# A second copy of the edge masks in PSUM, read by the spread of a graph convolution

## What was changed

The two PSUM banks of the second layer's result become one for the result and one for four mask buffers. Each mask of a convolution pass is computed a second time, into PSUM, and the spread reads it there; the sums on TensorE still read the mask in SBUF. With one result bank, the group matmuls wait for the copy of the pair before.

```diff
@@ edge_pass, phase
+        twinned = sems[28]
@@ edge_pass, vector
                     if edge_matrices:
-                        dve.wait_ge(masked, n + 1)
+                        V.tensor_tensor(m.mask_ps[h], meta(n, 0).unsqueeze(2).broadcast_to([P, TC, WN]),
+                                        m.node1[:, :].unsqueeze(1).broadcast_to([P, TC, WN]),
+                                        ALU.is_equal).then_inc(twinned, 1)
+                        dve.wait_ge(twinned, n + 1)
...
                                 m.xs[h].rearrange("s (t i) -> s t i", i=D)[:, tiles, :].unsqueeze(3)
                                 .broadcast_to([P, TS, D, WN]),
-                                m.mask[h][:, tiles, :].unsqueeze(2).broadcast_to([P, TS, D, WN]),
+                                m.mask_ps[h][:, tiles, :].unsqueeze(2).broadcast_to([P, TS, D, WN]),
                                 ALU.mult).then_inc(made, 1)
@@ edge_pass, tensor, group
-                pe.wait_ge(pj_sb, n)
-                out = m.ps_pj[h // 2]
+                pe.wait_ge(pj_sb, n + 3)
+                out = m.ps_pj
@@ edge_pass, scalar, copy_groups
-                nc.scalar.activation(m.pj[h // 2], m.ps_pj[h // 2], copy).then_inc(pj_sb, 2)
+                nc.scalar.activation(m.pj[h // 2], m.ps_pj, copy).then_inc(pj_sb, 2)
@@ build
-        m.ps_pj = [banks_p[:, h, 0:2 * TC * WN] for h in range(2)]
+        m.ps_pj = banks_p[:, 0, 0:2 * TC * WN]
+        m.mask_ps = [banks_p[:, 1, h * TC * WN:(h + 1) * TC * WN].rearrange("p (t n) -> p t n", n=WN) for h in range(L)]
```

More of the change, by code:

```diff
@@ L577, in edge_pass @@
                "eh_a", "eh_b", "eh_c", "eh_d", "st_a", "st_b", "st_c", "st_d", "masked", "made", "summed",
-               "g_done", "g_sb", "s_sb", "grouped", "pj_sb", "folded", "out_sb", "held_sp", "held_pool") as (
+               "g_done", "g_sb", "s_sb", "grouped", "pj_sb", "folded", "out_sb", "held_sp", "held_pool", "twinned") as (
             block, *sems):
```

## The computation

```python
eh = relu(e_feat @ en1_w.T + en1_b)                 # 200000 x 128
w_e = (eh @ en2_w.T + en2_b).reshape(-1, D, D)      # a matrix per edge
for _ in range(6):
    msg = einsum('ei,eio->eo', out[src], w_e)
    agg = segment_sum(msg, dst, num_segments=n_nodes) + conv_bias
    h = _gru_cell(relu(agg), h, ...)
    out = h
```

## Baseline

| | |
|---|---|
| time, median of 3 runs | 38849.65 us (38769.77 to 38882.64) |
| profiled execution: its own time | 39039.98 us |
| profiled execution: span of the trace | 39038.2 us |
| busy, share of the span: PE / DVE / ACT / POOL | 53% / 26% / 26% / 67% |
| L610 POOL, gathers | x21824, 24314.5 us, mean 1114 ns |
| L662 DVE, spreads | x2976, 6754.0 us, mean 2292 ns |
| L647 DVE, masks | x2728, 785.0 us, mean 288 ns |
| L771 ACT, copy of the second layer's result | x744, 285.1 us, mean 383 ns |

### Its profile

The page is one execution under the profiler, slowest core; times in us unless marked ns, Lnnn a source line. Parts: engine busy times, 40 slices in busy tenths (PEclk is TensorE's granted clock), DMA queues, the critical chain, the costliest instruction groups (busy, mean ns, idle before and its releaser), DMA issues. The chain is left out here.

```text
span 39038.2 us, 465905 instructions
## 1 busy us (share of the span) xinstructions
PE 20669.9 (53%) x139128; PEld 10107.9 (26%) x139128; DVE 10237.0 (26%) x14422; ACT 10042.7 (26%) x27640; POOL 26300.2 (67%) x23430
## 2 busy tenths in 40 slices
PE   5555001001001788888788888888888885001001
PEld 3333000000000333333333333333333432000000
DVE  7653000000000333333333333333333332000000
ACT  0013000000000444344344434434443442000000
POOL 6862665665665777677677767768776875665665
PEclk8778555555555899899899999989999997555555
DMA  2124114114114222422422332242242224114114
GB/s 60 23 59 138 13 13 16 13 13 16 13 13 15 53 53 51 48 53 54 47 53 54 51 49 53 53 48 54 54 49 50 54 53 34 13 13 16 13 13 16
DMA packets 2058079, 1520.36 MB, mean 39 GB/s; under 512 B 1419487, under 2 KB 1801927, under 8 KB 2054464
## 3 DMA queue, kind: packets, MB, share of 16 engines
q0 software_dynamic: 749568, 390.42, 16.6%
q1 hardware_dynamic: 878380, 953.21, 8.6%
q10 hardware_dynamic: 430032, 175.29, 1.7%
HBM read 1250.48 MB, written 253.52 MB: 39 GB/s over the span
## 5 line engine op out<-in xcount | busy, mean ns | idle before, releaser
L610 POOL DMA_INDIRECT sb_xs<-node_rows,sb_idx x21824 | 24314.5, 1114 | 11876.5 <-issue 6453.1
L699 PE MATMUL banks<-sb_spread,sb_eh_sb 128*128 128x512 f32 x23808 | 11755.8, 640 | 2062.3 <-issue 960.6
L662 DVE TENSOR_TENSOR sb_spread<-sb_xs,sb_mask 128x2048 f32<-128x2048 f32 x2976 | 6754.0, 2292 | 12139.3 <-DMA sb_xs<-node_rows,sb_idx 5941.1
L762 ACT ACTIVATE sb_g<-banks 128x512 f32<-128x512 f32 x11904 | 6715.1, 600 | 3363.7 <-PE banks L699 2484.6
L699 PEld LDWEIGHTS banks<-sb_spread,sb_eh_sb 128*128 128x128 f32 x23808 | 4537.4, 201 | 8116.0 <-issue 6369.7
L756 ACT ACTIVATE sb_s<-banks_s 32x32 f32<-32x32 f32 x10912 | 2048.2, 188 | 15423.1 <-remote 11096.5
L730 PE MATMUL banks_s<-sb_fold,sb_s 128*128 128x32 f32 x1984 | 626.0, 409 | 9961.2 <-ACT sb_s L756 8482.1
L647 DVE TENSOR_TENSOR sb_mask<-sb_meta_t,sb_node 128x128 f32<-128x128 f32 x2728 | 785.0, 288 | 13766.8 <-remote 9642.3
L712 PE MATMUL banks_p<-sb_g,sb_en 128*32 128x256 f32 x47616 | 3587.4, 386 | 538.8 <-issue 461.9
L730 PEld LDWEIGHTS banks_s<-sb_fold,sb_s 128*128 128x128 f32 x1984 | 497.4, 311 | 10062.4 <-issue 9904.5
L271 POOL DMA_INDIRECT slots<-sb_rows,sb_slot_u x1600 | 1985.0, 1241 | 699.7 <-issue 689.0
(11 more groups left out here) (182 smaller groups left out, 9507.2 us busy)
## 6 DMA issues: line engine op xcount, KB each, us to landing
sb_eh_sb<-eh SPq DMA_DIRECT2D x1488, 512.0 KB
sb_xs<-node_rows,sb_idx POOLq DMA_INDIRECT x21824
eh<-sb_eh_sb ACTq DMA_DIRECT2D x248, 512.0 KB, 3.3
sb_idx<-sb_src_t SPq DMA_DIRECT2D x2728, 4.0 KB
parts<-sb_part ACTq DMA_DIRECT2D x2728, 16.0 KB
sb_g<-parts SPq DMA_DIRECT2D x44, 992.0 KB
slots<-sb_zeros SPq DMA_DIRECT2D x16, 2294.0 KB, 45.8
sb_rowin<-slots SPq DMA_DIRECT2D x248, 148.0 KB, 3.3
```

Source lines behind the costliest of these rows:

```text
L610: nc.gpsimd.indirect_dma_start(m.xs[h][:, t * D:(t + 1) * D], None, m.node_dram, bass.IndirectOffsetOnAxis(ap=m.idx[h][:, t:t + 1], axis=0 ...
L662: V.tensor_tensor(m.spread[q], m.xs[h].rearrange("s (t i) -> s t i", i=D)[:, tiles, :].unsqueeze(3) .broadcast_to([P, TS, D, WN]), m.mask[ ...
L699: mm(m.ps_g[:, t % 4, :], m.eh[h][:, t * K:(t + 1) * K], m.spread[t // TS][:, t % TS, :, :], start=True, stop=True).then_inc(g_done, 1)
L762: nc.scalar.activation(m.g[h // 2][:, :, (h % 2) * TC + t, :], m.ps_g[:, t % 4, :].rearrange("k (i n) -> k i n", n=WN), copy).then_inc(g_s ...
```

## A guess before measuring

GpSimd's gather issue was taken to bound the convolution passes at 12.64 us per batch. With 11.2 us after the change, 1.44 us over 1,488 batches saves 2,140 us, giving 36,700 us; range 35,800 to 37,500 us.

## On the chip

New time over old: 1.047, so slower.

| | before | after |
|---|---|---|
| time, median of 8 runs each | 38880.39 us | 40708.14 us (40674.06 to 40723.7) |
| ratio to before, 95% interval | | 1.047 (1.0459 to 1.0482) |
| profiled execution: its own time, span | (above) | 40715.53 us, 40713.8 us |
| busy share PE / DVE / ACT / POOL | (above) | 53% / 26% / 25% / 56% |

The account below looks back on a forecast made before the run.

Parts of the forecast that it names:

- the spread of two SBUF inputs locks GpSimd out: Convolution passes: a gather issued under a spread with two SBUF inputs took 2.37 us.
- reading one input from PSUM ends this: Spread: a VectorE instruction with one PSUM input does not hold GpSimd back; a scatter after one took 1.18 us.
- gathers fall to about 0.95 us: Convolution passes: gathers fall from 1.257 us to about 0.95 us, taking 2.5 us per batch from the bound.
- The spread kept its speed: Spread on VectorE: an input in PSUM does not slow it, 692 ns for 512 columns.
- The second mask: Convolution passes: computing the mask again costs some 0.29 us per batch, on an engine with slack.
- The single result bank: Group matmuls: the copy they now wait for comes two batches before them, so the added cost is little.
- the one from GpSimd's freed time to the batch: Convolution passes: POOL would need 9.95 us per batch, and 11.2 us was taken, saving 1.44 us per batch.
- TensorE 7.3 us for its outer products: Convolution passes: PE needs 7.3 us for a batch's outer products when fed; groups and sums come on top.
- The rival that the prediction gave for a slower end: Every long VectorE instruction locks GpSimd, so the second mask adds about 0.15 us per batch: 39,070 us; chance of slower 0.04.
- gathers that land late: Passes without spreading: 11.66 us per batch although POOL works for 9.95, because they wait for gathers to land.

## Review

### Why the prediction failed: TensorE was taken as it ran beside slower gathers

The kernel became 4.7% slower (1.0459 to 1.0482) where 5.5% less time was forecast.

What held. The prediction said that the spread of two SBUF inputs locks GpSimd out, that reading one input from PSUM ends this, and that gathers fall to about 0.95 us. They fell from 1.26 us in the convolution passes to 0.95 us. The Trainium skill has this rule in "SBUF — State Buffer", section "Who interferes with whom": a VectorE instruction with two SBUF inputs contends with a GpSimd instruction that reads SBUF, one with at most one SBUF input, outside VectorE's 2-port modes, does not. These traces agree for gathers, which read their indices from SBUF: 1.26 against 0.95 us. The spread kept its speed (2288 ns for 2292), though the row that this was forecast from, 692 ns for 512 columns, is 1.35 ns a column where the spread took 1.12. The second mask took 294 ns. The single result bank was forecast to cost little; with it alone the kernel took 1.0002 of the time before (0.9987 to 1.0017).

The step that failed was the one from GpSimd's freed time to the batch. GpSimd would need 9.95 us for a batch's eight gathers, TensorE 7.3 us for its outer products and some more for groups and sums, and 11.2 us a batch was taken, a little under the 11.66 us of the passes without spreading. That took TensorE's time as given, whatever GpSimd does meanwhile, although TensorE was busy for 10.9 of the 12.6 us of a batch, stalls included. It is not given. With no gathers on GpSimd in these passes (SyncE brought fixed rows, as many and as long) the kernel took 34,027 us in its one run, TensorE was busy for all of a stretch of 2,000 us, and a batch took 9.5 us. One group of the second layer's matmuls, 64 records for two batches, took 3.66 us there. Beside gathers, with the idle time for which the profile shows no reason ("issue"), it took 5.44 us before the change and 7.79 us after it. The outer products are slowed by gathers too, but not more after the change than before it: 9.29 us a batch before and 9.26 us after, busy and idle time together, against 7.15 us without gathers. So the loss lies in the groups.

So the main cause is this: the lock was also a brake. While it held GpSimd, TensorE had stretches with fewer gathers beside it. Without it gathers come every 1.25 us beside the group, TensorE's matmuls start late, and the bound moves from GpSimd's issue (12.6 us a batch) to TensorE (13.7 us). Longer groups alone are (7.79 - 5.44) / 2 = 1.17 us a batch, 1,745 us over 1,488 batches; the measured loss is 1,828 us. Within the trace after the change, groups with at most two gathers begun near them took 3.66 us, groups with six 8.33 us. Three more runs hold this up. Putting the spread's mask back into SBUF, with the second mask and the one bank left as they were, gave 0.9984 of the time before (0.9968 to 1.0000). Keeping the gathers out of the groups, with the mask in PSUM, gave groups of 3.66 us, though that wait cost more than it saved (ratio 1.163). A pause on GpSimd after every second gather gave groups of 3.70 us, though it was too long and the kernel took 4.0% more than before. A fourth leaves a question: with the lock taken off one of the two spreads of a batch, groups took 4.29 us and the kernel 0.9951 of the time before (0.9937 to 0.9966), but the outer products took 10.27 us a batch. How much the rate of the gathers counts, and how much their place, is not settled.

The rival that the prediction gave for a slower end, that every long VectorE instruction locks GpSimd, was wrong: no gather is held by the spread any more. In a stretch of 2,000 us of these passes the longest gather took 1.03 us, against 3.06 us before.

The sign was in the trace of the kernel before. Its groups averaged 5.44 us, 462 us of "issue" idle time stood in the page's row on them, and that row was not read. Passes without spreading were seen to run at 11.66 us a batch for 9.95 us of GpSimd's work, and put down to gathers that land late. The trace does not bear that out: in the stretch of 1,000 us that was read, no wait is put down to a gather's landing. ScalarE's copies of the sums waited 754.8 us and GpSimd 154.8 us for "remote", a semaphore whose owner the profile does not show. A result of TensorE reached ScalarE late there too; the semaphore of these sums rose at 36119.58 us, and the copy that reads them started then:

```profile
36102.43 0.42 PE L687 MATMUL banks_s<-sb_mask,sb_xs 128*32 128x16 f32 x16
...
36119.60 0.82 ACT L756 ACTIVATE sb_s<-banks_s 32x32 f32<-32x32 f32 x4 [13.55 <-remote]
```

That gathers may hold up TensorE was not asked.

Left open: what it is in a gather issued by GpSimd that TensorE waits for, its instruction, its software queue or its scattered rows. The profile calls the time "issue" and "remote" and shows no owner. How short a pause would do was not tried.

### What to carry to other kernels

Before a stall is removed from an engine, look at what its neighbours do in that stall, and compare them in stretches with and without that engine's work; here groups took 5.44 us beside gathers that the lock held up and 3.66 us with none. Idle time called "issue" on an engine that is nearly the bound is a price that can grow when another engine speeds up. And a stall need not go as a whole: with the lock taken off one of the two spreads, and left where the group begins, the kernel was 0.5% faster than before, a small gain.

### What the runs showed of the hardware that was not expected

GpSimd's indirect gathers slow TensorE's group matmuls, which read none of the rows that are being gathered. A group of 64 matmul records took 3.66 us with no gathers, 7.79 us in the changed kernel, whose gathers come 1.25 us apart; 105 transfers of 1,024 rows of 128 bytes in 1,000 us, issued by SyncE, did not slow it.

TensorE's results also reach other engines late during an unbroken run of gathers. In the run that kept gathers out of the groups, sums recorded at 20498.95 us raised their semaphore at 20514.33 us, and ScalarE started at 20514.36 us, 4 us after the beginning of the last gather. With no gathers on GpSimd the semaphores of all 11,904 outer products rose at most 15 ns after the recorded end. Ends of matmuls are modelled, so the trace doesn't tell whether the matmul itself or its signal was late.
